# Scores negated, masked maximum turned into a masked minimum that applies the query scale, and the query cosine product read from PSUM, in a paged attention block between mixture layers

## The diff under test

The query half of the norm weights is multiplied by -1 when the rope tables are made, which negates the scores; the mask adds +1e30 in place of -1e30. The masked maximum becomes a masked minimum, and its scale is now the per-row factor `r_q` in place of 1.0, so `prob` holds scaled negated scores and `least` is the exponential's bias as it stands; the exponential's scale is the constant -1.0. The multiplication that made `neg_top` for each head is gone. POOL writes `r_q` directly: (sum of squares + 128e-6) to the power -0.5 has the head size's scale in it, and the two DVE instructions that scaled it at the end of the body are gone. The cosine product reads the projection from its PSUM bank in place of the copy `q_raw` (the sine product on POOL goes on reading the copy, and the wait of DVE for the copy stays); the projection of keys and values into that bank now waits for the cosine product, which itself comes after the copy.

```diff
--- before.py
+++ after.py
@@ -52,8 +52,8 @@
 GW = QW + KVW + OW
 CHUNK = GW // SEQS
 LW = CT * (DM + P)
-SCALE = 1.0 / float(np.sqrt(P))
-MASKED = -1e30
+MASKED = 1e30
+RMS_EPS = P * 1e-6
 
 
 TWO_PI_1 = 6.28125
@@ -225,6 +225,7 @@
     def tables(self, dve, link):
 
         dve.wait_ge(self.trig, 2)
+        link(dve.tensor_scalar(self.normw[:, 0:P], self.normw[:, 0:P], -1.0, None, ALU.mult))
         link(dve.tensor_scalar(self.turns[:, :, :], self.sin[:, :, :], -1.0, None, ALU.mult))
         for j in range(4):
             if j >= 2:
@@ -699,11 +700,11 @@
         ssq_q, ssq_k = sb("ssq_q", [P, QPK]), sb("ssq_k", [P, 1])
         rms_q, rms_k = sb("rms_q", [P, QPK]), sb("rms_k", [P, 1])
         minus_half = sb("minus_half", [P, QPK])
-        r_q, neg_r_q = pair("r_q", [P, QPK]), pair("neg_r_q", [P, QPK])
+        r_q = pair("r_q", [P, QPK])
         qt_hi, qt_lo = sb("qt_hi", [P, QPK * P], F32R), sb("qt_lo", [P, QPK * P], F32R)
         kt_hi, kt_lo = sb("kt_hi", [P, KEYS], F32R), sb("kt_lo", [P, KEYS], F32R)
         v_hi, v_lo = pair("v_hi", [P, KT + 1, P], F32R), pair("v_lo", [P, KT + 1, P], F32R)
-        top, neg_top = sb("top", [P, QPK]), sb("neg_top", [P, QPK])
+        least = sb("least", [P, QPK])
         den, inv = sb("den", [P, QPK]), sb("inv", [P, QPK])
         pt_hi, pt_lo = pair("pt_hi", [P, DM], F32R), pair("pt_lo", [P, DM], F32R)
         ot_hi, ot_lo = sb("ot_hi", [P, DM], F32R), sb("ot_lo", [P, DM], F32R)
@@ -717,8 +718,8 @@
         q_copied, kv_copied, q_squared, k_squared, expd, normed_1, hi_done, kc_hi_done, kn_hi_done, v_hi_done, w_hi_done, o_hi_done = (
             sem(n) for n in ("q_copied", "kv_copied", "q_squared", "k_squared", "expd", "normed_1", "hi_done", "kc_hi_done", "kn_hi_done", "v_hi_done", "w_hi_done", "o_hi_done"))
 
-        lo_done, kc_lo_done, kn_lo_done, maxed, biased, inverted, normed, q_scaled, q_cos, k_cos, k_roped, o_lo_done, summed, cleared = (
-            sem(n) for n in ("lo_done", "kc_lo_done", "kn_lo_done", "maxed", "biased", "inverted", "normed", "q_scaled", "q_cos", "k_cos",
+        lo_done, kc_lo_done, kn_lo_done, maxed, inverted, normed, q_cos, k_cos, k_roped, o_lo_done, summed, cleared = (
+            sem(n) for n in ("lo_done", "kc_lo_done", "kn_lo_done", "maxed", "inverted", "normed", "q_cos", "k_cos",
                              "k_roped", "o_lo_done", "summed", "cleared"))
 
         q_sin, q_roped, k_sin, q_mean, q_rms, k_mean, k_rms, v_lo_done, w_lo_done, rows_done, setup = (
@@ -858,11 +859,13 @@
 
                     pool.wait_ge(q_squared, n.times(1, 1))
                     if not n.first:
-                        pool.wait_ge(q_scaled, n.times(1))
+                        pool.wait_ge(q_rms, n.times(1))
                     held(pool, pool_held)
-                    pool.tensor_scalar(rms_q[:, :], ssq_q[:, :], 1.0 / P, 1e-6, ALU.mult, ALU.add).then_inc(q_mean, 1)
+                    pool.tensor_scalar(rms_q[:, :], ssq_q[:, :], RMS_EPS, None, ALU.add).then_inc(q_mean, 1)
                     pool.wait_ge(q_mean, n.times(1, 1))
-                    pool.tensor_tensor(rms_q[:, :], rms_q[:, :], minus_half[:, :], ALU.pow).then_inc(q_rms, 1)
+                    if i.off >= 1 or not isinstance(i.trip, int):
+                        pool.wait_ge(maxed, n.times(4, -4))
+                    pool.tensor_tensor(r_q[n.parity][:, :], rms_q[:, :], minus_half[:, :], ALU.pow).then_inc(q_rms, 1)
                 if more:
                     gather(m, range(KT - 2, KT) if cur else range(KT))
 
@@ -887,9 +890,9 @@
                 act.activation(out, ps[:, bank, 0:width], ACT.Copy).then_inc(hi_done, 1)
 
             def softmax_exp(i, h):
-                act.wait_ge(biased, i.times(4, h + 1))
-                act.activation(prob[:, i.parity, h, :], prob[:, i.parity, h, :], ACT.Exp, bias=neg_top[:, h:h + 1],
-                               scale=r_q[i.parity][:, h:h + 1], accum_out=den[:, h:h + 1]).then_inc(expd, 1)
+                act.wait_ge(maxed, i.times(4, h + 1))
+                act.activation(prob[:, i.parity, h, :], prob[:, i.parity, h, :], ACT.Exp, bias=least[:, h:h + 1],
+                               scale=-1.0, accum_out=den[:, h:h + 1]).then_inc(expd, 1)
 
             def body(i, prev, cur, nxt):
                 n = i.plus(1)
@@ -906,7 +909,6 @@
                     act.wait_ge(q_done, n.times(1, 1))
                     if not n.first:
                         act.wait_ge(q_sin, n.times(1))
-                        act.wait_ge(q_cos, n.times(1))
                         act.wait_ge(q_squared, n.times(1))
                     act.activation(q_raw[:, :], ps[:, BANK_P, :], ACT.Copy).then_inc(q_copied, 1)
                 if prev:
@@ -977,17 +979,15 @@
                 p = i.parity
                 if h == 0:
                     dve.wait_ge(mask_in[p], i.half(1) * 16)
-                    dve.wait_ge(q_scaled, i.times(1, 1))
+                    dve.wait_ge(q_rms, i.times(1, 1))
                 dve.wait_ge(s_done, i.times(4, h + 1))
+                if not i.first:
+                    dve.wait_ge(expd, i.times(4, h - 3))
                 held(dve, dve_held)
                 dve.tensor_tensor_reduce(prob[:, p, h, :].rearrange("p (a k) -> p a k", a=2),
                                          ps[:, BANK_S + 2 * (h % 2):BANK_S + 2 * (h % 2) + 2, 0:KEYS // 2],
-                                         mask[p][:, :].rearrange("p (a k) -> p a k", a=2), 1.0, -3.0e38, ALU.add, ALU.max,
-                                         top[:, h:h + 1]).then_inc(maxed, 1)
-                dve.wait_ge(maxed, i.times(4, h + 1))
-                if not i.first:
-                    dve.wait_ge(expd, i.times(4, h - 3))
-                dve.tensor_tensor(neg_top[:, h:h + 1], top[:, h:h + 1], neg_r_q[p][:, h:h + 1], ALU.mult).then_inc(biased, 1)
+                                         mask[p][:, :].rearrange("p (a k) -> p a k", a=2), r_q[p][:, h:h + 1], 3.0e38, ALU.add, ALU.min,
+                                         least[:, h:h + 1]).then_inc(maxed, 1)
 
             def invert(i, h):
                 dve.wait_ge(expd, i.times(4, h + 1))
@@ -1015,7 +1015,7 @@
                     if not n.first:
                         dve.wait_ge(turned, turn_no(i.plus(-1), QUERIES) + 1)
                     cosine = rope[n.parity][:, 0:P].unsqueeze(1).broadcast_to([P, QPK, P])
-                    dve.tensor_tensor(q_a[:, :].rearrange("p (h d) -> p h d", h=QPK), q_raw[:, :].rearrange("p (h d) -> p h d", h=QPK),
+                    dve.tensor_tensor(q_a[:, :].rearrange("p (h d) -> p h d", h=QPK), ps[:, BANK_P, :].rearrange("p (h d) -> p h d", h=QPK),
                                       cosine, ALU.mult).then_inc(q_cos, 1)
                 if prev:
                     lo(i, 2, pt_lo[0][:, :], DM, pt_hi[0][:, :])
@@ -1065,13 +1065,6 @@
                         dve.wait_ge(summed, i.times(1, -1))
                     here = att[:, ds(i.plus(-1).times(1) % SEQS, 1), :].rearrange("p a n -> p (a n)")
                     dve.tensor_tensor(here, ps[:, BANK_P, :], here, ALU.add).then_inc(summed, 1)
-                if nxt:
-
-                    dve.wait_ge(q_rms, n.times(1, 1))
-                    if i.off >= 1 or not isinstance(i.trip, int):
-                        dve.wait_ge(expd, n.times(4, -4))
-                    dve.tensor_scalar(r_q[n.parity][:, :], rms_q[:, :], SCALE, None, ALU.mult)
-                    dve.tensor_scalar(neg_r_q[n.parity][:, :], rms_q[:, :], -SCALE, None, ALU.mult).then_inc(q_scaled, 1)
 
             run(dve, body)
 
@@ -1188,7 +1181,7 @@
                 if nxt:
                     if not cur:
                         pe.wait_ge(first_lo_done, 5)
-                    pe.wait_ge(q_copied, n.times(1, 1))
+                    pe.wait_ge(q_cos, n.times(1, 1))
                     project(n, qkv_base, QW, 2 * P, ps[:, BANK_P, 0:2 * P], kv_done)
                 if prev:
                     values(i, 3)
```

## The computation

```python
q = _rmsnorm(x @ Wq.T, q_norm_w)      # t * rsqrt(mean(t*t) + 1e-6) * w, per head
k = _rmsnorm(x @ Wk.T, k_norm_w)
v = x @ Wv.T
q, k = _rope(q, pos), _rope(k, pos)   # [t1*cos - t2*sin, t2*cos + t1*sin]
k_all = concat([k_cache[block_table], k]);  v_all = concat([v_cache[block_table], v])
scores = einsum("bqhd,bkhd->bhqk", q, k_all) / sqrt(128)
scores = where(valid, scores, -1e30)
o = einsum("bhqk,bkhd->bqhd", softmax(scores), v_all)
return o @ Wo.T
```

## The kernel as it stood

| what | value |
|---|---|
| time, median of 3 | 1407.61 us (1406.3 to 1408.17) |
| profiled execution's span | 1402.1 us |
| PE busy | 1310.0 us, 93% |
| DVE busy | 1134.7 us, 81% |
| ACT busy / POOL busy | 847.9 us / 846.5 us, 60% each |
| PE from 300 to 1300 us | 965.84 us busy, granted clock 1.00 |
| DVE from 300 to 1300 us | 860.23 us busy |
| POOL `w_lo` split, one instruction | 1.57 us |
| DVE `neg_top` beside it, from 712.70 us | 1.58 us |
| one step (PE L1218 at 708.22 us and at 727.14 us) | 18.92 us |
| DVE `pt_lo` from PSUM and SBUF, 128x512 | mean 683 ns |
| DVE masked maximum, 128x640 | mean 811 ns |

### One profiled run, no edit

How to read it: one execution, slowest core, us unless ns; L and a number is a source line. 1 busy time by engine, 2 the same in 40 slices (tenths; PEclk the granted TensorE clock), 3 DMA queues, 4 the chain that set the end, 5 groups by cost and what they waited for, 6 DMA issues and landing times. The chain is left out here.

```text
span 1402.1 us, 28460 instructions
## 1 busy us (share of the span) xinstructions
PE 1310.0 (93%) x7280; PEld 1074.7 (77%) x7280; DVE 1134.7 (81%) x2469; ACT 847.9 (60%) x2123; POOL 846.5 (60%) x982
## 2 busy tenths in 40 slices
PE   5976999999999999999999999999999999999969
PEld 4765878778887877788787878878777777878747
DVE  6455888888888888888888888888888887889754
ACT  5224666676666667666666766666666666666610
POOL 3307666666666666667666666666666666666220
PEclk9997999999999999999999999999999999999989
DMA  7244333322333333233333323333332333332041
GB/s 280 97 136 134 109 112 112 103 96 90 108 108 112 112 103 99 88 107 108 112 112 103 98 89 107 108 112 112 103 102 87 109 105 112 112 103 76 6 124 61
DMA packets 77268, 149.61 MB, mean 107 GB/s; under 512 B 10816, under 2 KB 31680, under 8 KB 76992
## 3 DMA queue, kind: packets, MB, share of 16 engines
q1 hardware_dynamic: 64960, 115.80, 25.5%
q0 software_dynamic: 12288, 33.57, 7.5%
HBM read 138.32 MB, written 11.01 MB: 107 GB/s over the span
## 5 line engine op out<-in xcount | busy, mean ns | idle before, releaser
L891 ACT ACTIVATE prob<-prob,neg_top,r_q 128x640 f32<-128x640 f32 x256 | 235.7, 921 | 327.8 <-DVE neg_top L990 326.4
L801 POOL DMA_INDIRECT kv<-in_kv,rows x256 | 264.0, 1031 | 107.3 <-issue 54.5
L974 DVE TENSOR_TENSOR pt_lo<-ps,pt_hi 128x512 fp32r<-128x512 f32 x320 | 218.7, 683 | 31.8 <-ACT pt_hi L887 31.5
L983 DVE CUSTOM_DVE_ANT_0 prob<-ps,mask 128x640 f32<-128x640 f32 x256 | 207.6, 811 | 7.3 <-PE ps L288 2.9
L1101 PE MATMUL ps<-cst,prob 128*128 128x128 f32 x1280 | 195.6, 275 | 2.7 <-DVE prob L1003 2.2
L887 ACT ACTIVATE pt_hi<-ps 128x512 fp32r<-128x512 f32 x320 | 188.7, 590 | 12.1 <-PE ps L1101 11.4
L286 PE MATMUL ps<-w_hi,xs 128*128 (+1 forms) x512 | 181.2, 354 | 13.9 <-DVE w_lo L966 12.0
L1101 PEld LDWEIGHTS ps<-cst,prob 128*128 128x128 f32 x1280 | 154.5, 140 | 45.4 <-DVE prob L1003 11.4
L286 PE MATMUL ps<-kt_hi,qt_hi 128*128 128x320 f32 x512 | 181.5, 354 | 4.1 <-DVE top L983 3.3
L287 PE MATMUL ps<-w_lo,xs 128*128 (+1 forms) x512 | 175.0, 342 | 0.0
L288 PE MATMUL ps<-w_hi,xs 128*128 (+1 forms) x512 | 174.8, 341 | 0.0
(11 more groups left out here) (241 smaller groups left out, 3073.8 us busy)
## 6 DMA issues: line engine op xcount, KB each, us to landing
xs<-x_split SPq DMA_DIRECT2D x64, 512.0 KB, 3.3
mask<-mask_tab SPq DMA_DIRECT2D x64, 320.0 KB, 3.9
w_raw<-in_att_w SPq DMA_DIRECT2D x63, 320.0 KB, 2.9
rope<-rope_tab SPq DMA_DIRECT2D x64, 256.0 KB, 3.6
kv<-in_kv,rows POOLq DMA_INDIRECT x256, 3.0
prob<-in_att_w SPq DMA_DIRECT2D x1, 2560.0 KB, 12.9
mask_tab<-mask_part SPq DMA_DIRECT2D x8, 320.0 KB, 2.2
x<-in_x SPq DMA_DIRECT2D x2, 1024.0 KB, 8.2
```

The costliest lines, as they stand in the source:

```text
L801: pool.indirect_dma_start(kv[p][:, j, :], None, t["kv"], bass.IndirectOffsetOnAxis(ap=rows[p][:, j:j + 1], axis=0)).then_inc(kv_in[p], 16)
L891: act.activation(prob[:, i.parity, h, :], prob[:, i.parity, h, :], ACT.Exp, bias=neg_top[:, h:h + 1], scale=r_q[i.parity][:, h:h + 1], acc ...
L974: dve.tensor_tensor(out, ps[:, bank, 0:width], hi_part.bitcast(F32), ALU.subtract).then_inc(lo_done, 1)
L983: dve.tensor_tensor_reduce(prob[:, p, h, :].rearrange("p (a k) -> p a k", a=2), ps[:, BANK_S + 2 * (h % 2):BANK_S + 2 * (h % 2) + 2, 0:KEY ...
```

## Expected

PE was taken as almost gapless, waiting mainly for DVE's low parts: 1407.6 us less 70 us for those waits, with 5 us from small gaps and some 5 us given back, made about 1338 us, 80% range 1316 to 1372 us.

## On the chip

The edit saved 7.1% of the run time.

The kernel after takes 1306.4 us (1304.91 to 1308.94) against 1406.95 us for the kernel before, measured beside it: ratio 0.9286, interval 0.9266 to 0.9305. That is 7.1% or about 100 us faster, beyond the fast end of the forecast range (1316 us). The profiled span is 1304.2 us.

A forecast was written before the change was run, and what follows sets the result against it.

The forecast's parts named there:

- the small gaps on PE: On PE around the keys' turn: may shrink by 5 us, with some 5 us given back by ACT's order and keys' chain.
- The waits for the low parts: PE waiting for DVE's low parts of the probabilities: both of a step go, about 0.57 us each, some 124, 70 us.
- DVE's load: Work taken off DVE by dropping `neg_top` and `r_q` products and shortening the cosine product: about 3.8 us of 17 a step.
- The estimate that the first exponential starts 1.6 us earlier: In each step's attention, with DVE's load reduced, the first exponential starts about 1.6 us earlier.
- The way to end slower: Minimum with per-row scale takes twice 811 ns, putting 3.2 us a step on DVE: about 1425 us; slower had chance 0.04.
- The new wait of the key projection: Key projection on PE waiting for the cosine product: should cost nothing, as that product is ready well before.

The follow-up runs named there:

- the softmax part alone: Kernel after with the cosine product reading the copy `q_raw` again and the key projection waiting for that copy, as before: 1315.12 us, ratio 0.9361.

## Looking back

### Why the prediction was wrong in size and right in direction

The forecast was 1338 us with a range of 1316 to 1372 us; 1306.4 us was measured, ratio 0.9286 (0.9266 to 0.9305). The direction and the mechanism held; one term of the sum, the small gaps on PE, was taken as nothing and was 28 us.

**Main cause of the outcome.** In the kernel before, DVE multiplied each head's row maximum by the query factor, one element a row from two SBUF tiles. For head 0 this fell on POOL's split of the next weights and stood still until that ended: 1.61 us on average, where 0.16 us is enough. The first exponential, the copy of the queries, the cosine product and all low parts of the probabilities behind it came late, and PE, which bounds the kernel, waited for them twice a step. With only the form of that instruction changed (one tensor times a per-row scalar, nothing removed or moved) the kernel took 1318.59 us, ratio 0.939; with the form changed for head 0 alone 1328.99 us, ratio 0.945 (0.9395 to 0.9505); for heads 1 to 3 alone 1398.19 us, ratio 0.995 (0.9929 to 0.9971). So one stall a step, taken away alone, gives 5.5% of the 7.1%. That the change also removed the instruction, with its semaphore, matters little: with it removed and the cosine product left as it was the kernel took 1315.12 us, ratio 0.9361 (0.9307 to 0.9414), against 1318.59 us, ratio 0.939 (0.9337 to 0.9442), with its form alone changed. The shorter exponential matters little too: the exponential at its old length in the new kernel gave 1310.08 us.

The Trainium skill ("SBUF — State Buffer", SBUF: two separate sides) states that GpSimd and DVE share one pair of ports by an exclusive lock, which DVE needs for an instruction in a mode that uses both ports, or with two SBUF inputs while GpSimd's reads SBUF; whichever starts first has it for its whole instruction, and the other fully blocks. The trace agrees on the blocking: 1.58 us for one element beside a 1.57 us split, both ending together (in all 37 steps looked at within 0.04 us), and the same product with one tensor and one per-row scalar took 0.21 us within such a split. On who goes first it agrees for two long products, in the kernel with the softmax part alone changed: where POOL's sine product started before DVE's cosine product, DVE's took 1.77 us, and where DVE's started 0.03 us earlier, it took 0.69 us and POOL's 1.81 us in place of 1.32 us. For the one-element product it does not, by the recorded starts: in the kernel before DVE's is up to 0.11 us ahead of the split and still ends with it.

**The waits for the low parts: right.** The forecast took each at 0.57 us, idle time plus the refill behind it, 124 of them, 70 us. Both went. By distances between starts on PE, the third of a step's five products with the values fell from 1.24 to 0.69 us and the last two from 1.95 to 1.40 us, 1.10 us together or 69 us over 63 steps.

**The small gaps: the step that failed.** The forecast gave 5 us for them and took 5 us back, because the keys' chain through ACT, POOL and DVE would run with little slack. They were 0.45 us a step, 28 us: the scores of head 0 went from 1.13 to 0.98 us, the transposes of the cached keys from 0.54 to 0.44 us, the first transposes of the probabilities from 0.49 to 0.36 us, and all else lost 0.07 us. Nothing was given back in the loop: in the step after 700 us of the new kernel the last product ahead of the new keys' transpose starts at 713.16 us, while DVE had finished those keys at 712.84 us. Only one wait for the keys ahead of 150 us is longer, 4.5 us in place of 1.3 us.

These gaps are waits for DVE as well. PE's own list does not have them: the idle time ahead of a matmul is counted from the modelled end of the one before. But the weight loads' list had them in the kernel before, from 300 to 1200 us: 46 waits, 8.2 us, for the normalised probabilities ahead of the transposes at the end of a step, and 47, 12.6 us, without a named cause behind the scores of head 0, where by the code the next projection waits for DVE's addition to `att`. After the change the first is gone and 0.7 us of the second is left. That the second is DVE's addition is read from the code and from starts 0.24 us behind its end, and no run tests it alone. The distances had them too: other transposes of probabilities took 0.35 us (0.40 us right behind a wait) and those at the end of a step 0.49 us, the scores of a later head 0.96 us and those of head 0 1.13 us. 69 and 28 us make the 98 us of the trace.

**DVE's load: about right.** 3.8 us a step were forecast to go, 3.1 us went. The cosine product fell to 685 ns as estimated. The minimum took 880 ns with a per-row scale where the maximum took 811 ns, and the normalisation went from a mean of 554 to 640 ns: that of head 0 now meets POOL's split. These two take back 0.5 us a step; the rest of the difference is not broken down. The estimate that the first exponential starts 1.6 us earlier about held, 1.5 us: it went from 0.75 us after the start of the product that follows the query projection on PE to 0.74 us before it.

**The parts do not add.** The forecast did not say which part gives what. The cosine product from PSUM alone gave 1368.06 us (37 us), by removing the wait in the third product with the values. The softmax part alone gave 1315.12 us (90 us) and left neither wait, though the cosine product was still slow in half of its steps. Together they give 100 us: the cosine part is worth some 9 us on top.

**The way to end slower: fell.** The forecast put a minimum with a per-row scale at up to twice the 811 ns of the maximum, 1425 us, a figure without a worked price; it costs 69 ns.

**The new wait of the key projection: harmless, as forecast.** The profile shows it once, for 1.6 us at 117 us, and not in the 900 us looked at. Of the last 12 us, between the kernel with only the other form of the multiplication (1318.59 us) and the kernel after, the cosine product makes some 9 us, as above; the other 3 us are within the spread of these runs. Open is also what the second half of the wait in the last two products owes to head 2: with the form changed for heads 1 to 3 alone it fell from 1.95 to 1.67 us, but other stages gave most of that back.

### What to carry to other kernels

A tiny instruction whose mean is several times its minimum is worth more attention than a long one: look at it by its place in the loop, see what the other engine does at that time, and try another form of it (one tensor and a per-row scalar, or an operand in PSUM) before anything is restructured. Measure the new form in its place: it helped here for one element a row, and did not for the normalisation of 640 (below). To price the relief of a pipeline that one engine bounds, compare on that engine the distances between starts of like stages, the delayed with the undelayed ones, and sum all the excess: PE's list of waits showed 36 us for a gain of 98 us. Read the weight loads' list of waits as well. Do not add the gains of two parts that feed the same wait.

### What the runs showed of the hardware

- DVE's product of one element a row took 0.16 us at its shortest with two SBUF tensors, and 1.6 to 1.7 us beside POOL's weight split. As one tensor and a per-row scalar it took a steady 0.21 us with all four heads in that form, and not one of 40 steps had it above 0.3 us for any head.
- One tensor and a per-row scalar did not keep a larger instruction free. In the kernel after the normalisation of 128x640 took 0.71 to 0.83 us in the 39 cases where POOL's split was still going, and 0.57 us on average in the other 82 (timeline of after):

```profile
406.15 1.58 POOL L809 TENSOR_TENSOR w_lo<-w_raw,w_hi 128x640 f32 x1
...
407.28 0.81 DVE L1003 TENSOR_SCALAR prob<-prob,inv 128x640 f32<-128x640 f32 x1
...
414.92 0.55 DVE L1003 TENSOR_SCALAR prob<-prob,inv 128x640 f32<-128x640 f32 x1
```

- For the one-element product the recorded start does not tell who has to wait. With the cosine product alone changed, DVE's product starts ahead of POOL's split and still ends with it (timeline of that kernel):

```profile
712.40 1.71 DVE L989 TENSOR_TENSOR neg_top<-top,neg_r_q 128x1 f32<-128x1 f32 x1
712.52 1.56 POOL L808 TENSOR_TENSOR w_lo<-w_raw,w_hi 128x640 f32 x1
```

- ACT's exponential over 128x640 with a bias tile took 824 ns with a constant scale and 915 to 921 ns with a scale from a tile. DVE's masked reduction of the same shape took 811 ns as a maximum with a constant scale and 880 ns as a minimum with one from a tile; which of the two differences costs the 69 ns was not tried.
